# Attention ordered by halves of the queries: second halves of all head groups first, then first halves, two groups a round

**Profile.** How to read it: one execution, slowest core, us unless ns; L and a number is a source line. 1 busy time by engine, 2 the same in 40 slices (tenths; PEclk the granted TensorE clock), 3 DMA queues, 4 the chain that set the end, 5 groups by cost and what they waited for, 6 DMA issues and landing times. The chain is left out here.

```text
span 9477.6 us, 102293 instructions
## 1 busy us (share of the span) xinstructions
PE 7914.4 (84%) x33684; PEld 4015.1 (42%) x33684; DVE 7518.7 (79%) x11589; ACT 4325.4 (46%) x8247; POOL 4192.9 (44%) x2633
## 2 busy tenths in 40 slices
PE   5788797887978879788887988879888797887978
PEld 2344353443434434354343544435344353443534
DVE  5787978879688796877878778797787977879777
ACT  2535445354452644525445354453534535355353
POOL 1451815518154271632716336172461724518155
PEclk8999999999999999999999999999999999989999
DMA  3010020200202002020020200102011020100202
GB/s 81 1 43 13 5 50 1 54 1 5 51 1 54 1 9 46 0 54 1 13 42 0 55 1 23 33 0 55 1 27 28 0 55 1 39 17 5 51 1 54
DMA packets 265207, 230.19 MB, mean 24 GB/s; under 512 B 26947, under 2 KB 237635, under 8 KB 264531
## 3 DMA queue, kind: packets, MB, share of 16 engines
q1 hardware_dynamic: 264678, 223.50, 10.8%
HBM read 151.60 MB, written 70.25 MB: 23 GB/s over the span
## 5 line engine op out<-in xcount | busy, mean ns | idle before, releaser
L665 POOL TENSOR_TENSOR arena<-arena 128x1024 f32<-128x1024 f32 x1024 | 2435.1, 2388 | 1182.5 <-DVE arena L1080 775.4
L813 ACT ACTIVATE PS<-arena,Aneg 128x512 f32<-128x512 f32 x2048 | 1411.9, 691 | 1656.6 <-DVE XNT L1120 931.0
L731 ACT ACTIVATE arena<-PS 128x512 f32<-128x512 f32 (+3 forms) x3072 | 1285.5, 510 | 859.9 <-PE PS L1315 854.9
L986 DVE TENSOR_REDUCE pm<-PS 128x1 f32<-128x512 f32 (+3 forms) x1728 | 1050.2, 663 | 274.4 <-PE PS L1294 175.4
L1439 PE MATMUL PS<-XNT,identf 128*128 128x512 f32 x2048 | 985.4, 604 | 309.9 <-POOL XNT L648 309.9
L627 POOL TENSOR_SCALAR_AFFINE_SELECT arena<-arena 128x512 f32<-128x512 f32 x512 | 328.1, 641 | 2058.1 <-ACT arena L731 2058.1
L1291 PE MATMUL PS<-arena 96*128 96x512 bf16 (+3 forms) x3072 | 1087.3, 377 | 126.0 <-PEq L1523 52.8
L1439 PE MATMUL PS<-arena,identf 128*128 128x512 f32 x2048 | 996.0, 609 | 163.9 <-DVE arena L1096 163.9
L1315 PE MATMUL PS<-arena 99*128 99x512 bf16 (+3 forms) x3072 | 888.5, 330 | 5.5
L1424 PE MATMUL PS<-arena,sel 96*128 96x512 bf16 x1664 | 504.3, 385 | 405.6 <-DVE arena L1096 335.9
L1327 PE MATMUL PS<-arena 128*32 128x512 f32 (+3 forms) x6144 | 651.3, 497 | 40.3 <-ACT arena L738 35.7
(11 more groups left out here) (150 smaller groups left out, 13495.7 us busy)
## 6 DMA issues: line engine op xcount, KB each, us to landing
pieces_scratch<-arena SPq DMA_DIRECT2D x816, 64.0 KB
arena<-pieces_scratch SPq DMA_DIRECT2D x68, 384.0 KB, 9.1
arena<-pieces_scratch SPq DMA_DIRECT2D x85, 256.0 KB, 9.4
arena<-in_x SPq DMA_DIRECT2D x17, 1024.0 KB, 5.7
U<-in_x SPq DMA_DIRECT2D x17, 1024.0 KB, 5.6
arena<-pieces_scratch SPq DMA_DIRECT2D x136, 128.0 KB, 9.3
out<-X SPq DMA_DIRECT2D x64, 256.0 KB, 13.3
arena<-pieces_scratch SPq DMA_DIRECT2D x17, 768.0 KB
```

The costliest lines, as they stand in the source:

```text
L665: nc.gpsimd.tensor_tensor(DB[:, n % 2], DTU[:, j, half(th)].unsqueeze(1).to_broadcast([P, SP2, TH]), BB[:, SP2 * sg:SP2 * (sg + 1), :], AL ...
L731: A(PT[s % len(PT)][:, hh, 0:w], bank(t_bank(n))[:, 0:w], ACT.Exp, scale=DH ** -0.5)\
L813: A(bank(da_bank(m)), DT[:, j, half(th)], ACT.Exp, scale=Aneg[:, j, SP2 * sg + ss:SP2 * sg + ss + 1]).then_inc(S("dA"), 1)
L986: V_.tensor_reduce(out=dst, in_=bank(r % 3)[:, 0:share * w].rearrange("p (h w) -> p h w", h=share), op=ALU.max, axis=AX.X, negate=True).th ...
```

**Timings so far.**

| | before |
|---|---|
| time, median of 3 runs | 9492.4 us (9489.47 to 9493.67) |
| time of the profiled execution | 9479.75 us |
| span of its profile | 9477.6 us |
| busy PE / DVE / ACT / POOL | 7914.4 / 7518.7 / 4325.4 / 4192.9 us |
| share of the span PE / DVE / ACT / POOL | 84% / 79% / 46% / 44% |
| mean granted TensorE clock | 0.956 of full speed |
| maxima reductions (L986) | 1728, 1050.2 us busy, 663 ns each |
| first-pass scores (L1291) | 3072, 1087.3 us busy |
| second-pass scores (L1315) | 3072, 888.5 us busy |
| value products (L1327) | 6144, 651.3 us busy, 497 ns each |
| exponentials (L731) | 3072, 1285.5 us busy, 510 ns each |

**Task.**

```python
qkv = x @ Wqkv
q, k, v = jnp.split(qkv, 3, axis=-1)
...
scores = jnp.einsum('bhqd,bhkd->bhqk', Q, K) / math.sqrt(Dh)
scores = jnp.where(causal, scores, jnp.finfo(scores.dtype).min)
attn = jax.nn.softmax(scores, axis=-1)
y = jnp.einsum('bhqk,bhkd->bhqd', attn, V)
```

**Modification.** The work is listed as eight tasks (head group, half of the queries). The first four tasks are the second halves of groups 0 to 3, each a round of its own; then come the first halves, two groups a round. So there are six rounds of maxima instead of four, each with 32 first-pass and 32 second-pass units. The query operand is laid out with its halves outermost, and the transfers of its second half come group by group, those of its first half for all heads at the end. Transposed maxima of a round of first halves are written by six transfers instead of three.

```diff
-S_UNITS = [(hh, i, c) for i in range(NT) for c in range(1 + (i * P) // TH) for hh in range(HG)]
-NS1 = len(S_UNITS)
+NHT = NT // NTH
+TASKS = [(g, 1) for g in range(NG)] + [(g, 0) for g in range(NG)]
+ROUND_OF = [g if qc else NG + g // 2 for g, qc in TASKS]
+SLOT = [0 if qc else g % 2 for g, qc in TASKS]
+NROUND = ROUND_OF[-1] + 1
+
+S_SEQ = [(k, hh, i, c) for k, (g, qc) in enumerate(TASKS) for i in range(qc * NHT, (qc + 1) * NHT)
+         for c in range(1 + qc) for hh in range(HG)]
+NU = len(S_SEQ)
+S_END = [sum(ROUND_OF[k] <= n for k, _, _, _ in S_SEQ) for n in range(NROUND)]
+
+T_STEPS = [(k, j) for k, (g, qc) in enumerate(TASKS) for j in range((qc + 1) * TH // P)]
+NST = len(T_STEPS)
+NTU = NST * HG
+LAG = 14
+T_AT = []
+for _n in range(NTU):
+    T_AT.append(max(T_AT[-1] + 1 if T_AT else 0, S_END[ROUND_OF[T_STEPS[_n // HG][0]]] + LAG))
...
-T_STEPS = [(qc, j) for qc in range(NTH) for j in range((qc + 1) * TH // P)]
-NS2 = NST * HG
-LAG = 14
-STEP_AT = NS1 + LAG + HG - 1
...
-        QS = view(0, 8192, BF16).rearrange("p (h t) -> p h t", h=H)
+        QS = view(0, 8192, BF16).rearrange("p (q h t) -> p q h t", q=NTH, h=H)
...
+        mt_at = {S_END[r] + 2: r for r in range(NROUND)}
+        pieces_at = {S_END[r] + 3: r for r in range(NROUND)}
...
-                stack(sp, 0, heads, slice(0, T), stacked[g])
+                stack(sp, 0, heads, half(1), stacked[g])
+            stack(sp, 0, ALL, half(0), stacked_a)
...
-            for g in range(NG):
-                if g:
-                    sp.wait_ge(S("mrow"), 16 * PIECES * g)
-                sp.wait_ge(S("mpiece"), g + 1)
-                for n in range(PIECES):
-                    sp.dma_start(QS[SR + n:SR + n + 1, g * HG:(g + 1) * HG, :], mp[:, g % 2, n, :])\
-                      .then_inc(S("mrow"), 16)
+            for r in range(NROUND):
+                sp.wait_ge(S("mpiece"), r + 1)
+                for k, (g, qc) in enumerate(TASKS):
+                    if ROUND_OF[k] == r:
+                        part = slice(SLOT[k] * HG * NHT, (SLOT[k] + 1) * HG * NHT)
+                        for n in range(PIECES):
+                            sp.dma_start(QS[SR + n:SR + n + 1, qc, g * HG:(g + 1) * HG, :], mp[part, r % 2, n, :])\
+                              .then_inc(S(f"mrow{r}"), 16)
```

More of the change, by code:

```diff
@@ L59, in link @@
         self.wait()
-S_UNITS = [(hh, i, c) for i in range(NT) for c in range(1 + (i * P) // TH) for hh in range(HG)]
-NS1 = len(S_UNITS)
+NHT = NT // NTH
[14 more added lines that the diff above has]
+    T_AT.append(max(T_AT[-1] + 1 if T_AT else 0, S_END[ROUND_OF[T_STEPS[_n // HG][0]]] + LAG))
+T_OF = {u: n for n, u in enumerate(T_AT)}
 def s_width(i, c):
@@ L74, in s_share, with last_step @@
     return min(HG, TH // s_width(i, c))
-S_LAST = [hh % s_share(i, c) == s_share(i, c) - 1 for hh, i, c in S_UNITS]
+S_LAST = [hh % s_share(i, c) == s_share(i, c) - 1 for _, hh, i, c in S_SEQ]
 NRED = sum(S_LAST)
-T_STEPS = [(qc, j) for qc in range(NTH) for j in range((qc + 1) * TH // P)]
-NST = len(T_STEPS)
-NS2 = NST * HG
-LAG = 14
-STEP_AT = NS1 + LAG + HG - 1
-def last_step(oc):
-    g, qc = divmod(oc, NTH)
-    return NST * g + sum(1 for q, _ in T_STEPS if q <= qc) - 1
+def last_step(k):
+    return max(s for s, (m, _) in enumerate(T_STEPS) if m == k)
 def build(nc, x_in, wqkv_in, wproj_in, ipw_in, convw_in, convb_in, xpw_in, dtw_in, dtb_in, alog_in, d_in, opw_in,
@@ L134, in build @@
         rms = sb("rms", [P, NT])
-        pm = sb("pm", [P, 2, HG, NT])
-        px = sb("px", [P, 2, HG, NT - TH // P])
+        pm = sb("pm", [P, 2, 2, HG, NHT])
+        px = sb("px", [P, 2, HG, NHT])
         rl = sb("rl", [P, 2, 4 * HG])
@@ L324, in _ @@
                 nc.vector.memset(mhalf[:, :], -0.5)
+                nc.vector.memset(pm[:, :, :, :, :], 0.0)
                 wsc, wrc, wam = (t[:, 0, 0:16] for t in (sc, rs, am))
@@ L358, in build @@
         stacked = [ctx.enter_context(nc.semaphore(f"stacked_{g}")) for g in range(NG)]
+        stacked_a = ctx.enter_context(nc.semaphore("stacked_a"))
         sem = {n: ctx.enter_context(nc.semaphore(n)) for n in names}
@@ L367, in build, with row_count, s_unit @@
         ov = out.rearrange("b (i p) c -> b p i c", p=P)
[L368 to L372, removed]
-        U_END = max(y_at) + 1
[L374 to L380, removed]
+        last_of = [last_step(k) for k in range(len(TASKS))]
+        pv_at = [T_AT[HG * s + HG - 1] + 2 * HG for s in range(NST)]
+        pv_of = {u: s for s, u in enumerate(pv_at)}
+        evac_at = {pv_at[s]: k for k, s in enumerate(last_of)}
+        ot_at = {pv_at[s] + HG: k for k, s in enumerate(last_of)}
+        y_at = {pv_at[s] + HG + 2: k for k, s in enumerate(last_of)}
+        U_END = max(y_at) + 1
+        def row_count(r):
+            return 16 * PIECES * ROUND_OF.count(r)
+        mt_at = {S_END[r] + 2: r for r in range(NROUND)}
+        pieces_at = {S_END[r] + 3: r for r in range(NROUND)}
+        def s_unit(u):
+            k, hh, i, c = S_SEQ[u]
+            return k, TASKS[k][0], hh, i, c, s_width(i, c), sum(S_LAST[:u]), s_share(i, c)
         def t_unit(n):
             s, hh = divmod(n, HG)
-            g, st = divmod(s, NST)
-            qc, j = T_STEPS[st]
+            k, j = T_STEPS[s]
+            g, qc = TASKS[k]
             q0 = max(j * P, qc * TH)
-            return s, hh, g, qc, j, q0, (qc + 1) * TH - q0
-        DIAG_STEP = [q0 == j * P for _, _, _, _, j, q0, _ in (t_unit(HG * s) for s in range(NST * NG))]
-        T6 = -(-(NU - NS1 - LAG) // 6) * 6
+            return s, hh, k, g, qc, j, q0, (qc + 1) * TH - q0
+        DIAG_STEP = [q0 == j * P for _, _, _, _, _, j, q0, _ in (t_unit(HG * s) for s in range(NST))]
+        T6 = -(-sum(u < NU for u in T_AT) // 6) * 6
         def t_bank(n):
@@ L505, in stack @@
                 n = DH * (hi - lo)
-                sp.dma_start(((QS, KS)[qk])[row:row + n, heads, cols],
+                sp.dma_start(KS[row:row + n, heads, cols] if qk else QS[row:row + n, cols.start // TH, heads, :],
                              pcd[qk, heads, lo:hi, :, cols].rearrange("h n d t -> (n d) h t"))\
@@ L518, in build @@
         N_GROUP = 16 * (len(RUNS[0]) + len(RUNS[1]))
+        N_FIRST = 16 * len(RUNS[0])
         ALL = slice(0, H)
@@ L554, in sync_program @@
                 sp.sem_clear(stacked[g])
+            sp.wait_ge(stacked_a, N_FIRST)
+            sp.sem_clear(stacked_a)
             sp.wait_ge(S("dB"), NM)
@@ L565, in sync_program @@
             sp.wait_ge(S("stack"), 16 * N_STACK)
-            sp.wait_ge(S("mrow"), 16 * PIECES * NG)
+            for r in range(NROUND):
+                sp.wait_ge(S(f"mrow{r}"), row_count(r))
         def pad_v(own):
@@ L621, in quantized @@
                       .then_inc(S("xd"), 1)
-            for s in range(NST * NG):
+            for s in range(NST):
                 if DIAG_STEP[s]:
@@ L724, in scalar_program @@
             for u in range(U_END):
-                n = u - NS1 - LAG
-                if 0 <= n < NS2 * NG:
-                    s, hh, g, qc, j, q0, w = t_unit(n)
+                n = T_OF.get(u)
+                if n is not None:
+                    s, hh, k, g, qc, j, q0, w = t_unit(n)
                     act.wait_ge(S("ST"), n + 1)
@@ L978, in vector_program @@
                 if u < NU:
-                    g, hh, i, c, w, r, share = s_unit(u)
-                    if g >= 2 and u % NS1 == 0:
-                        dve.wait_ge(S("mT"), g - 1)
+                    k, g, hh, i, c, w, b, share = s_unit(u)
+                    r = ROUND_OF[k]
+                    if r >= 2 and u == S_END[r - 1]:
+                        dve.wait_ge(S("mT"), r - 1)
                     if hh % share == share - 1:
                         heads = slice(hh + 1 - share, hh + 1)
-                        dst = px[:, g % 2, heads, i - TH // P] if c else pm[:, g % 2, heads, i]
-                        dve.wait_ge(S("S"), r + 1)
-                        V_.tensor_reduce(out=dst, in_=bank(r % 3)[:, 0:share * w].rearrange("p (h w) -> p h w", h=share),
+                        dst = (px[:, r % 2] if c else pm[:, r % 2, SLOT[k]])[:, heads, i % NHT]
+                        dve.wait_ge(S("S"), b + 1)
+                        V_.tensor_reduce(out=dst, in_=bank(b % 3)[:, 0:share * w].rearrange("p (h w) -> p h w", h=share),
@@ L987, in vector_program @@
                                          op=ALU.max, axis=AX.X, negate=True).then_inc(S("red"), 1)
[L988 to L993, removed]
-                    mt = PS[0:HG * NT, 7, 0:P]
[L995 to L1001, removed]
+                    if r < NG and u == S_END[r] - 1:
+                        dve.wait_ge(S("red"), sum(S_LAST[:u + 1]))
+                        V_.tensor_tensor(pm[:, r % 2, 0], pm[:, r % 2, 0], px[:, r % 2], ALU.min).then_inc(S("pmax"), 1)
@@ new lines, in vector_program @@
+                if u in pieces_at:
+                    r = pieces_at[u]
+                    mt = PS[0:HG * NT, 7, 0:P]
```

(52 more changed lines are left out.)

**After the run.** Run time went up by 0.58%.

| | before | after |
|---|---|---|
| time, median of 5 runs | 9492.4 us (9482.36 to 9493.67) | 9542.91 us (9539.05 to 9548.37) |
| ratio | | 1.0058, 95% interval 1.0047 to 1.0069 |
| span of the profile | 9477.6 us | 9541.0 us |
| mean granted TensorE clock | 0.956 | 0.951 |

The changed kernel is slower by 0.58%, 50 us. The page of the changed kernel, first its busy times, then its DMA packets, then two groups of instructions: the maxima reductions and the second-pass scores (after the bar: busy, mean ns | idle before, and what ended most of it).

The account below looks back on a forecast made before the run. TensorE was taken to bound the stretch where both passes overlap. Savings of 5.2 and 7.2 us against 12.1 and 2 us added gave 1.7 us an item, 27 us over 16 items, taken as 23: 9515 us, range 9430 to 9590.

Parts of the forecast that it names:

- three stretches of attention: Each item's attention: first-pass scores only, both passes together, second pass only; shifting them almost cancels, 0.3 us saved an item.
- The scores alone: Start of an item's attention, before the first exponential: 18,432 instead of 22,528 score columns, 5.2 us saved an item.
- The overlap: Middle of attention, both passes running, TensorE-bound: 22,528 more columns at 0.539 ns each, 12.1 us added an item.
- strongest way to a faster kernel: Both passes together at 0.42 ns a column add only 9.5 us, extra rounds hidden: 9446 us; chance of faster 0.29.
- The clock: Start of both passes running together, 5 us sooner: TensorE-bound work at half speed, a possible loss up to 2.6 us an item.
- The second pass alone: End of attention: last round is two first-half blocks, 14.5 us, not a whole group, 21.7 us; 7.2 us saved an item.
- Two more rounds: Six rounds of maxima instead of four, with transposes, dependent VectorE operations and row transfers: 1 us each, 2 us an item.
- attention part of the prediction: Net over an item's attention: 0.3 us saved against 2 us for extra rounds of maxima, 1.7 us lost an item.

**Why the prediction was right in its direction and missed the main cause.**

The main cause of the loss: the queries' halves are now loaded apart, in elements of 1 KB instead of 2 KB, SyncE's last DMA issues of an item are held up by this, and the barrier at the end of the item waits for SyncE. TensorE is idle there 7.42 us an item instead of 3.52.

The prediction gave 9515 us, 9430 to 9590, with slower as the likeliest; the changed kernel took 9542.91 us against 9492.4. The direction and the range held. The sum behind them did not have the term that made the loss, so the direction was in good part luck: attention alone got longer by 0.94 us an item, 15 us in the whole time, which would have been within 0.2%, and with the hold-up taken away the changed kernel is no slower than the kernel before.

**The step that failed** is the frame of the sum: it said that the change acts on the three stretches of attention (scores alone, overlap of both passes, second pass alone) and priced only those, 1.7 us an item. Attention got longer by 0.94 us an item (137.50 to 138.44). The other 2.80 us of the 3.74 us an item arose at the turn from one item to the next, from the last exponential to the next first score: 449.01 us instead of 446.21. The diff had the cause in it. The queries' halves are loaded apart, so each row of a transfer is 512 queries, 1 KB, where it was 1024 queries, 2 KB. The page counts 295207 packets instead of 265207 for the same bytes, and 26,112 of the 30,000 more come from this. SyncE issues these transfers and then the outputs as the last thing it does in an item, its issues are held up, and the barrier waits for it: in one item its last issue ended 5.96 us after VectorE's last instruction instead of 0.55, and as a mean over 15 items 4.45 us instead of 0.75. This costs 3.9 us of TensorE's idle time an item, more than the whole loss; 1.1 us of it is hidden, since VectorE's last instruction came that much sooner after the last exponential, for a reason that stays open.

**This is shown, from both sides.** In the kernel before, 1 KB elements alone, with as many transfers and bytes as it had, gave 9552.71 us against 9488.58, ratio 1.0064 (1.0047 to 1.0081), and TensorE's mean idle time at the barrier was 6.90 us. In the changed kernel, moving the load of the first halves behind the turn gave 9475.12 us, ratio 0.9985 (0.9976 to 0.9995), with attention unchanged at 138.50 us and the idle time back at 3.51 us. Three more transfers of the old size in the kernel before gave 9494.69 us, ratio 1.0009 (0.9999 to 1.0018): the number of issues is a small part. How the queue holds an issue back, by its depth or by the memory, was not tried; the DMA engines are nearly full at the turn in both kernels (a mean share of 0.93 in the 23 us around it before, 1.04 in 25 us after).

The Trainium skill (Perfetto Trace Analysis, DMA Optimizations) says that small DMAs, under 2 KB, carry a significant overhead for each transfer. Read as the length of an element, this is what the run with 1 KB elements shows: 64 us more in the whole time for half the length at the same bytes. The Trainium skill (DMA: Bandwidth & Descriptors, Why small descriptors are slow) names a fixed cost for each packet and 32 bytes of descriptor metadata for each operation; no run here separates these.

**The scores alone**, up to the first exponential, were to save 5.2 us, by the share of TensorE columns that fall away. They saved 6.10. VectorE's reductions there are 37 instead of 48, a larger cut than that of the columns (18%), which may be why; it was not tried.

**The overlap** was to cost 12.1 us, by TensorE columns at 0.539 ns. It cost 13.24. Over the items of the changed kernel the overlap is 89.87 us plus 0.485 us for each microsecond that the granted clock spends at 1.2 GHz inside it (items 1 to 14 of the trace, correlation 0.9999). Of that low level the changed kernel has 4.29 us an item, the kernel before 1.28. Taking 0.485 of each away leaves 89.87 against 78.09, 11.8 us of added work (11.7 with the slope of the kernel before, which is 0.40), so the columns priced it to 0.4 us. The prediction's strongest way to a faster kernel, 0.42 ns for each of the 22,528 added columns, did not come true: it was about 0.52 ns.

**The clock** was named as a possible loss of up to 2.6 us an item; it was 3.01 us more at the low level, times 0.485, 1.5 us. In both kernels the level rises shortly after the exponentials begin, but not at once: on average 31.2 us after the item's first score before, 28.1 us after the change, while the overlap begins at 29.9 and 23.8 us.

**The second pass alone**, at the end of attention, was to save 7.2 us and saved 6.20. Two blocks of first halves do take 7.25 us each, but the last round waits for a DMA: 17.6 us over the run, since six row transfers precede it and not three. With the first halves in rounds of one head group each, three transfers precede it, the wait is gone, and the second pass alone takes 21.55 us, 7.36 less than before: the 7.2 of the prediction.

**Two more rounds** were priced at 1 us each. Going from six rounds to eight, at the same start of every unit, lengthened the overlap by 0.56 us, and with the clock taken out as above 0.44 us: 0.2 us a round. TensorE is the bound there, and VectorE has slack (71.39 of 88 us busy). The real price of the last rounds was their six transfers, 1.2 us an item, which the prediction had listed but not weighed apart.

So the attention part of the prediction, 1.7 us an item, was too high: the scores alone saved 0.9 us more than forecast and the 2 us for the rounds did not come on top, against 1.0 us less saved in the second pass alone and 1.1 us more in the overlap, where the clock cost 1.5. And the total was too low because of the turn.

**What to carry to other kernels.**

When a diff changes the layout of a buffer, read every transfer that fills it: its elements may have become shorter though bytes and data are the same, and a queue that was just in time is then late. Check what each engine does last before a barrier, the one that issues the transfers too; an item costs what its last engine costs, and a load that is needed late can be issued behind the barrier. Price a stage by its bound engine's columns and put the clock beside it as a term of its own: the columns agreed with the trace to 0.4 us, the clock cost 1.5 us where at most 2.6 had been allowed for, and neither would have found the loss.

**What the runs showed of the hardware.**

- Twelve query transfers with 1 KB instead of 2 KB elements, 1,536 more packets, held SyncE's issues up: the 24 query and key transfers of an item were issued in 17.44 us instead of 12.55 (means over 15 items of the kernel before, with and without the short elements), and the item's turn grew by 3.82 us. A single issue is usually 0.43 us here; in the changed kernel single issues near the end of an item took up to 2.81 us.
- One microsecond of low clock in the TensorE-bound overlap costs 0.49 us in the changed kernel and 0.40 us in the kernel before, and in 14 items of each the line through this is straight within a few hundredths of a microsecond.
- The granted clock stays at 1.2 GHz in the scores-only stretch (0.50 from 3072 to 3094 us), where TensorE waits again and again for VectorE's reductions. It rises 3.0 to 5.9 us after the first exponential in the changed kernel, and 0.7 to 2.9 us after it in the kernel before.
